# A graph network's setup stage: first-slot search on ScalarE, window slots in the order kept, split row loads, feature split behind the first one-hots

**Profiler page.** One profiled execution on the slowest core, in us unless ns is written; L12 is line 12 of the kernel. 1 busy time (PEld: TensorE's weight loads), 2 busy tenths in 40 slices (PEclk: granted clock), 3 DMA queues, 4 the chain that ended last, 5 costly groups with the idle time before them and its releaser, 6 DMA issues.

```text
span 1981.0 us, 42856 instructions
## 1 busy us (share of the span) xinstructions
PE 1488.9 (75%) x16090; PEld 1117.8 (56%) x16187; DVE 1227.1 (62%) x3817; ACT 353.5 (18%) x801; POOL 1132.3 (57%) x1090
## 2 busy tenths in 40 slices
PE   0742899679679899965777877778887887877786
PEld 0732556335477677743656655655665665665564
DVE  6986999550388889863544555554455455455554
ACT  5044555200022222230010000010000001000000
POOL 0400000880177777416777777777777777777773
PEclk9985899889859989976878888887788778888887
DMA  3200220023111111103232223222222223222221
GB/s 114 66 28 0 105 105 2 15 91 117 41 48 47 45 48 49 27 22 89 81 80 79 80 79 81 80 79 79 79 80 81 79 79 80 77 79 79 81 78 39
DMA packets 65584, 132.92 MB, mean 67 GB/s; under 512 B 20113, under 2 KB 45752, under 8 KB 64225
## 3 DMA queue, kind: packets, MB, share of 16 engines
q0 software_dynamic: 49216, 99.10, 18.8%
q1 hardware_dynamic: 16282, 32.55, 4.6%
HBM read 114.32 MB, written 17.24 MB: 66 GB/s over the span
## 4 chain that ended last, share of the span: by engine, by line
POOL 32%; PE 23%; issue 18%; DVE 17%; DMA 7%; ACT 2%; DVEq 1%; POOLq 1%; SPq 0%; ACTq 0%
POOL arena L567 26%; POOL H L543 6%; PE bank L1621 6%; PE bank L1463 6%; DMA arena<-table_scratch,arena 4%; DVE oh_words L854 4%; PE bank L1641 2%; PE bank L1624 1%; PE bank L1467 1%; DVE aggT L384 1%; PE bank L1440 1%; PE bank L1626 1%; DVE arena L711 1%; PE bank L1480 1%; DVE arena L1061 1%
## 5 line engine op out<-in xcount | busy, mean ns | idle before, releaser
L567 POOL DMA_INDIRECT arena<-table_scratch,arena x831 | 797.7, 960 | 268.7 <-issue 247.4
L1621 PE MATMUL bank<-arena 128*128 128x256 bf16 (+15 forms) x3369 | 591.3, 283 | 184.9 <-DVE arena L1043 121.3
L1624 PE MATMUL bank<-arena 128*128 128x48 bf16 x2493 | 508.0, 225 | 0.0
L1621 PEld LDWEIGHTS bank<-arena 128*128 128x128 bf16 x3369 | 314.0, 110 | 137.1 <-DMA arena<-table_scratch,arena 62.3
L1036 DVE TENSOR_TENSOR arena<-arena 128x80 bf16<-128x80 bf16 (+1 forms) x342 | 86.2, 293 | 379.7 <-PE bank L1626 379.6
L1624 PEld LDWEIGHTS bank<-arena 128*128 128x128 bf16 x2493 | 278.0, 112 | 1.3
L1463 PE MATMUL bank<-arena,H 128*128 128x400 bf16 x1200 | 235.5, 343 | 27.9 <-DVE H L386 27.9
L543 POOL DMA_INDIRECT H<-table_scratch,H x196 | 213.3, 1088 | 64.9 <-issue 53.9
L1323 ACT COPY arena<-bank 128x512 f32<-128x512 f32 x98 | 59.0, 602 | 883.4 <-PE bank L1626 883.4
L1040 DVE TENSOR_SCALAR arena<-iota_h,arena 128x256 bf16<-128x256 int16 x831 | 180.7, 294 | 0.0
L1463 PEld LDWEIGHTS bank<-arena,H 128*128 128x128 bf16 x1200 | 109.7, 100 | 102.6 <-DVE H L386 20.5
(11 more groups left out here) (258 smaller groups left out, 1827.1 us busy)
## 6 DMA issues: line engine op xcount, KB each, us to landing
arena<-table_scratch,arena POOLq DMA_INDIRECT x831
spill_scratch<-arena SPq DMA_DIRECT2D x4, 2500.0 KB, 7.8
arena<-spill_scratch SPq DMA_DIRECT2D x4, 2500.0 KB, 8.7
H<-table_scratch,H POOLq DMA_INDIRECT x196
table_scratch<-H SPq DMA_DIRECT2D x5, 480.0 KB, 2.9
table_scratch<-H SPq DMA_DIRECT2D x1, 1600.0 KB, 7.1
out_dram<-arena SPq DMA_DIRECT2D x24, 64.0 KB
edge_scratch<-arena SPq DMA_DIRECT2D x1, 1208.5 KB
```

Source lines behind the costliest of these rows:

```text
L567: g.indirect_dma_start(ring[:, n, :], None, table3, bass.IndirectOffsetOnAxis(ap=idxs[:, n:n + 1], axis=0)).then_inc(landed[n // RJ], 16)
L1621: t_.matmul(bank[q % 2][:, (a0 - q * QD) * R:(a1 - q * QD) * R], row, seg[:, (a0 - d0) * R:(a1 - d0) * R], start=False, stop=False, skip_g ...
L1624: t_.matmul(bank[2][:, 0:3 * P].rearrange("p (k d) -> p k d", d=P)[:, :, d0:d0 + RD], row, tim, start=False, stop=False, skip_group_check= ...
```

**Old kernel.**

| quantity | value |
|---|---|
| median of three runs | 1981.2 us (1980.96 to 1984.17) |
| profiled execution, its time | 1982.92 us |
| profiled execution, its span | 1981.0 us |
| busy PE / VectorE / ScalarE / GpSimd | 1488.9 / 1227.1 / 353.5 / 1132.3 us |
| VectorE busy, 0 to 55 us and 55 to 108 us | 35.27 and 52.45 us |
| VectorE busy, 168 to 192 us and 192 to 232 us | 22.82 and 39.97 us |
| granted TensorE clock, 168 to 192 us and 232 to 350 us | 0.55 and 1.00 |

**Reference program.**

```python
h = relu(layernorm(x))
x = x + L0(h)    # twice: h = segment_sum((h*out_norm @ W)[src], dst)*in_norm + b (relu between),
                 # then segment_sum(h[src]*eweight1, dst)
h = relu(layernorm(x))
x = x + L1(h)    # segment_sum by (dst, edge type), divided by counts, times 16 relation matrices;
                 # a part weighted by w = exp(-0.1*td)/sum, td = (max - time)/(max - min); layernorm
```

**Change tried.** All 27 counts go to ScalarE, which also makes the starts; these are written to memory and read back so that window (t, p) holds slot t*128 + p, with 128 partitions instead of 124. The two copies of edge weights go from ScalarE to GpSimd. The check that the destinations are sorted moves behind the packing. Each row load or store of 125 partitions becomes one of 120 and one of 5. The split into three parts takes four operations instead of five; the first split is done by VectorE for three pieces behind the first 16 batches of one-hots and by GpSimd for two pieces.

```diff
             ch.step(e.tensor_copy(H3[:, t0:t1, F:2 * F], r))
             ch.here()
-            ch.step(e.tensor_tensor(r, r, H3[:, t0:t1, F:2 * F], ALU.subtract))
-            ch.here()
-            return e.tensor_copy(H3[:, t0:t1, 2 * F:3 * F], r)
+            return e.tensor_tensor(H3[:, t0:t1, 2 * F:3 * F], r, H3[:, t0:t1, F:2 * F], ALU.subtract)
...
-            sp.dma_start(dst_rows[:, 0:EC], dst.rearrange("(p c) -> p c", p=EP)).then_inc(s_dst, 16)
+            def load_rows(to, of, done):
+                for p0, p1 in ((0, EP - 5), (EP - 5, EP)):
+                    sp.dma_start(to[p0:p1], of[p0:p1]).then_inc(done, 16)
+            load_rows(dst_rows[:, 0:EC], dst.rearrange("(p c) -> p c", p=EP), s_dst)
...
-            sp.wait_ge(s_ixw, 1)
+            sp.wait_ge(s_st, 1)
             sp.dma_start(start_dram.rearrange("(p j) -> p j", j=PD), st[:, 0:PD]).then_inc(s_sout, 16)
             sp.wait_ge(s_sout, 16)
+            sp.dma_start(startw, start_dram.rearrange("(t p o) -> p t o", p=P, o=WD)[:, :, 0],
+                         allow_slow_non_contiguous=True).then_inc(s_startw, 16)
...
+            for f, (rows, there) in enumerate(((ew1_rows, s_ew1), (ew_rows, s_ew))):
+                pool.wait_ge(there, 32)
+                g.tensor_copy(edge_rows[:, :, 1 + f].bitcast(F32), rows).then_inc(s_weights, 1)
             pool.wait_ge(s_ixw, 1)
-            pool.wait_ge(s_edges, 32)
+            pool.wait_ge(s_sorted, 1)
+            pool.wait_ge(s_edges, 48)
             for t in range(WT):
                 g.indirect_dma_start(win[:, t].rearrange("p c f -> p (c f)"), None, edge_dram,
-                                     bass.IndirectOffsetOnAxis(ap=ixw[0:PW, t:t + 1], axis=0)).then_inc(s_win, 16)
+                                     bass.IndirectOffsetOnAxis(ap=ixw[:, t:t + 1], axis=0)).then_inc(s_win, 16)
...
+                for i in (3, 4):
+                    pool.wait_ge(s_h, i + 1)
+                    split(early, g, i * TP, (i + 1) * TP).then_inc(s_h3q, 1)
                 relation_weights(Chain(pool, s_poolch))
...
-            for n, j in enumerate(SIDE):
-                if n > 1:
-                    dve.wait_ge(s_above, n - 1)
-                v.tensor_scalar(reach_b[:, n % 2], reach_d, float(j), None, ALU.is_lt, ALU.add,
-                                accum_out=cnt[:, j:j + 1]).then_inc(s_above, 1)
...
-            v.tensor_copy(ixw, st[:, 0:PD:WD]).then_inc(s_ixw, 1)
...
-            split_pieces(0)
...
             def fast_onehots():
-                with dve.Fori(0, NBATCH // 4) as b:
-                    for k in range(2):
-                        onehots_bf16(b * (2 * HB) + k * HB, k, b * 4 + (2 * k + 2))
+                first = GB // 4 - 1
+                for b0, b1 in ((0, first), (first, NBATCH // 4)):
+                    with dve.Fori(b0, b1) as b:
+                        for k in range(2):
+                            onehots_bf16(b * (2 * HB) + k * HB, k, b * 4 + (2 * k + 2))
+                    if b0 == 0:
+                        split_pieces(0)
...
-            a.copy(edge_rows[:, :, 1].bitcast(F32), ew1_rows).then_inc(s_weights, 1)
...
-            act.wait_ge(s_near, 1)
-            for j in range(SIDE[0]):
+            act.wait_ge(s_near, 2)
+            for j in range(PD + 1):
                 if j > 1:
                     act.wait_ge(s_below, j - 1)
                 a.activation(reach_a[:, j % 2], reach_d, ACT.Sign, bias=between[:, j:j + 1], scale=-1.0,
                              accum_out=cnt[:, j:j + 1]).then_inc(s_below, 1)
+            act.wait_ge(s_below, PD + 1)
+            a.activation(st, cnt, ACT.Identity, bias=reach0[:, 2:3], scale=0.5).then_inc(s_st, 1)
+            act.wait_ge(s_startw, 16)
+            a.copy(ixw, startw).then_inc(s_ixw, 1)
...
-                    a.copy(to[:, 0:NW - 1].rearrange("p (w t) -> p t w", t=WT)[:, t0:t0 + n, :],
-                           slots[:, :, 0:PW - 1]).then_inc(s_tpf, 1)
+                    w0, w1 = t0 * P, min((t0 + n) * P, NW)
+                    a.copy(to[:, w0:w1], bank[4 + u % 4][:, 0:w1 - w0]).then_inc(s_tpf, 1)
```

More of the change, by code:

```diff
@@ L59, in gnn_kernel @@
     PD = WD * WT
-    PW = -(-NW // WT)
     BW = 10
@@ L64, in gnn_kernel @@
     REACH = 1280
-    SIDE = range(16, PD + 1)
-    assert FIRSTS * GRAIN == EC and PD <= GRAIN // 4 and (PW - 1) * WT == NW - 1
+    assert FIRSTS * GRAIN == EC and PD <= GRAIN // 4 and NW <= WT * P
     NBATCH = NW // BW
@@ L174, in gnn_kernel @@
         st16 = sb("st16", [P, 1])
+        startw = sb("startw", [P, WT])
         ixw, ix16 = sb("ixw", [P, WT], I32), sb("ix16", [P, 1], I32)
@@ L216, in carve @@
             return v
-        dst_rows = carve([EP, EC + 1], I32, reset=True)
-        src_rows, typ_rows = (carve([EP, EC], I32) for _ in range(2))
+        src_rows, typ_rows = carve([EP, EC], I32, reset=True), carve([EP, EC], I32)
+        dst_rows = carve([EP, EC + 1], I32)
         ew1_rows = carve([EP, EC])
@@ L234, in gnn_kernel @@
         ohhi = carve([EP, 2, HCOL // 2, HH, 2], BF16)
-        win = carve([PW, WT, P, 3], I32, reset=True)
-        key_i, lo_i, ok_i = (carve([PW, WT, P], I32) for _ in range(3))
+        win = carve([P, WT, P, 3], I32, reset=True)
+        key_i, lo_i, ok_i = (carve([P, WT, P], I32) for _ in range(3))
         assert at[0] <= rows_end
@@ L244, in gnn_kernel @@
         ok16, tyf16 = low_i.bitcast(F32), dst_i.bitcast(F32)
-        run = aggT[0:RP, 0:RCAP * 3].bitcast(I32).rearrange("p (c f) -> p c f", f=3)
+        run_all = aggT[:, 0:RCAP * 3].bitcast(I32)
+        run = run_all[0:RP, :].rearrange("p (c f) -> p c f", f=3)
         AT = carve([P, 2, GROUP], reset=True)
@@ L289, in gnn_kernel @@
         ramp_i = oh_words[:, RC:RC + P].bitcast(I32)
-        spare = oh_words[:, RC + P:RC + P + 2 * REACH].bitcast(BF16).rearrange("p (a b c) -> p a b c", a=2, b=2)
-        reach_a, reach_b = spare[:, 0], spare[:, 1]
+        reach_a = oh_words[:, RC + P:RC + P + REACH].bitcast(BF16).rearrange("p (a c) -> p a c", a=2)
         basis_s = oh_words[:, 0:NB * F].rearrange("p (b f) -> p b f", f=F)
@@ L319, in gnn_kernel @@
         g_wr, g_poolch = sem("g_wr"), sem("g_poolch")
-        s_diag, s_firsts, s_ixr, s_reach, s_near, s_below, s_above, s_ixw, s_ix16 = (
-            sem(n) for n in ("diag", "firsts", "ixr", "reach", "near", "below", "above", "ixw", "ix16"))
+        s_diag, s_firsts, s_ixr, s_reach, s_near, s_below, s_st, s_sorted, s_ixw, s_ix16 = (
+            sem(n) for n in ("diag", "firsts", "ixr", "reach", "near", "below", "st", "sorted", "ixw", "ix16"))
         s_packed, s_weights, s_win, s_run, s_keys, s_cols16 = (
@@ L324, in gnn_kernel @@
         s_hoh, s_hmm, s_degT, s_degps = (sem(n) for n in ("hoh", "hmm", "degT", "degps"))
-        s_edges, s_sout, s_sin = sem("edges"), sem("sout"), sem("sin")
+        s_edges, s_sout, s_sin, s_startw = sem("edges"), sem("sout"), sem("sin"), sem("startw")
         s_dve = sem("dve")
@@ L340, in gnn_kernel @@
         v_landed = [sem(f"v_landed{i}") for i in range(VRING // RJ)]
-        s_poolsplit, s_h3p = sem("poolsplit"), sem("h3p")
+        s_poolsplit, s_poolsplit0, s_dvesplit0 = sem("poolsplit"), sem("poolsplit0"), sem("dvesplit0")
+        s_h3p, s_h3q = sem("h3p"), sem("h3q")
         s_hist, s_histps = sem("hist"), sem("histps")
@@ L383, in split @@
             ch.here()
-            ch.step(e.tensor_tensor(r, r, H3[:, t0:t1, F:2 * F], ALU.subtract))
-            ch.here()
-            return e.tensor_copy(H3[:, t0:t1, 2 * F:3 * F], r)
+            return e.tensor_tensor(H3[:, t0:t1, 2 * F:3 * F], r, H3[:, t0:t1, F:2 * F], ALU.subtract)
         @block.sync
         def _(sp):
-            sp.dma_start(dst_rows[:, 0:EC], dst.rearrange("(p c) -> p c", p=EP)).then_inc(s_dst, 16)
[L392 to L395, removed]
+            def load_rows(to, of, done):
+                for p0, p1 in ((0, EP - 5), (EP - 5, EP)):
+                    sp.dma_start(to[p0:p1], of[p0:p1]).then_inc(done, 16)
+            load_rows(dst_rows[:, 0:EC], dst.rearrange("(p c) -> p c", p=EP), s_dst)
+            load_rows(src_rows, src.rearrange("(p c) -> p c", p=EP), s_src)
+            load_rows(typ_rows, etype.rearrange("(p c) -> p c", p=EP), s_typ)
+            load_rows(ew1_rows, eweight1.rearrange("(p c) o -> p (c o)", p=EP), s_ew1)
+            load_rows(ew_rows, eweight.rearrange("(p c) -> p c", p=EP), s_ew)
             sp.wait_ge(s_ends, 1)
@@ L403, in _ @@
             sp.wait_ge(s_weights, 2)
-            sp.dma_start(edge_dram[0:E, :].rearrange("(p c) f -> p (c f)", p=EP),
-                         edge_rows.rearrange("p c f -> p (c f)")).then_inc(s_edges, 16)
+            for p0, p1 in ((0, EP - 5), (EP - 5, EP)):
+                sp.dma_start(edge_dram[0:E, :].rearrange("(p c) f -> p (c f)", p=EP)[p0:p1],
+                             edge_rows.rearrange("p c f -> p (c f)")[p0:p1]).then_inc(s_edges, 16)
```

(93 more changed lines are left out.)

**Forecast.** VectorE was taken to bound the opening before, the search chain after. Savings of 12, 7.5, 7.5, 3.2 and 0.8 us sum to 31, giving 1950 us, with 1939 to 1962 holding it 8 times in 10.

**After the run.** Change in run time: -1.7%.

The change makes the kernel faster: 1947.11 us (median of four runs, 1944.52 to 1949.09) against 1981.08 us for the kernel before, a ratio of 0.9828 with a 95% interval of 0.9809 to 0.9847. That is 34.0 us.

What follows compares the result with a forecast made beforehand.

Steps and rivals of the forecast that it cites:

- The sum, 31 us: Whole kernel: the savings forecast for the opening, the exponential's wait and the three splits, together 31 us.
- VectorE, busy without a break, bounds the opening before the change: Opening: packing, 11 first-slot counts and the histogram keep VectorE busy until it meets the reduced maximum at 107.55 us.
- The loads start the search earlier: Start of the opening: balanced row loads should start VectorE's packing earlier, with gathered destinations on ScalarE near 15 us.
- The counts become a chain that ends later than VectorE, so the histogram's earlier end is partly lost: Opening: 27 ScalarE counts, read-back and gathers reach the reduction near 96 us; VectorE idles from 80; 12 us saved, not 27.
- Contiguous slots shorten the wait for the exponential by 7.5 us: VectorE before scaling: ScalarE's copies into contiguous columns cut the 8.04 us wait to about 0.5.
- Moving the first split saves 7.5 us: Before the one-hots: split leaves, three pieces return later (10 us), GpSimd's two pieces delay VectorE about 3 us.
- One operation less is worth 0.8 us in the second split and 3.2 in the third: Later splits: 0.8 us on each of four VectorE pieces in the third; 0.8 in all in the second, tied to GpSimd.
- It ends slower if the read-back takes 40 us: Single-element read-back: gathers start near 100, reduction at about 130, total about 1985 us; chance of slower 0.03.

**Why the prediction was right, and which of its terms were mis-sized.**

The forecast was 1950 us with 1939 to 1962, and 1947.11 was measured. The main cause of the gain is the earlier end of the opening: VectorE reads GpSimd's reduction of the edge weights at 89.62 us instead of 107.55. With 125-row transfers, 11 counts on VectorE and the sorted check ahead of the packing put back together, this point went to 108.51 and the time to 1964.1, so about 17 of the 34 us come from these three edits. With the slots interleaved again alone the time was 8.5 us longer, with the first split put back ahead of the one-hots alone 0.7, less than the runs of one kernel differ by. Some 8 us are left. The operation dropped from each piece of the split accounts for about 7 of them in the traces (3.7, 1.0 and 2.3 us in the three splits), but no run put it back, so this share is read from rows and not shown by the time.

The sum, 31 us, came close to the 34 in part by luck: 17.9 us came at the reduction where 12 were forecast, while the moved split and the third split gave 3 us less than their terms.

- **VectorE, busy without a break, bounds the opening before the change.** It did set the time there, but it was not busy throughout. It stood idle for 11.95 us until a late column of destinations came, which the check that the destinations are sorted waits for, and made the relative destinations, on which the counts run, only behind that. The timeline of VectorE before (start us, length us; in the bracket the idle time and what ended it):

```profile
21.97 1.02 DVE L640 TENSOR_TENSOR arena<-arena 125x825 f32<-125x825 int32 x1 [11.95 <-DMA arena<-in_dst_dram]
...
25.22 0.89 DVE L651 TENSOR_SCALAR arena<-arena,target 128x1280 bf16<-128x1280 int32 x1
```

- **The loads start the search earlier.** The start came as forecast (14.13 us, near 15), but the forecast gave all of it to the loads and had no term for the move of the check. With 125-row transfers put back alone, the relative destinations came at 19.66 us, not at the 25.22 of before. With 125-row transfers and 11 counts on VectorE put back they came at 18.89, and with the check ahead of the packing as well at 26.19, behind 11.97 us of waiting.
- **The counts become a chain that ends later than VectorE, so the histogram's earlier end is partly lost.** Right. The histogram ended near 81 us and VectorE then waited 8.54 us. The size was off: I had 12 us saved and 17.9 came. I took 10 us for writing the starts, reading them back and casting them, an estimate with no row behind it; from the end of the starts at 51.84 to the first gather it took 4.8. And I took 35.4 us from first gather to reduction; it took 32.6. The 13 gathers together were 1.7 us shorter, since two of them fell behind the end of the histogram, where one takes 0.94 us instead of about 2, and GpSimd's idle time ahead of the reduction was 1.0 us shorter. These two terms were 8.0 us too long. Making the starts and the reduction itself, 0.3 and 0.4 us, were left out, and the sum of 96.7 was rounded down to 96, which leaves the 6 us.
- **Contiguous slots shorten the wait for the exponential by 7.5 us.** Right: 7.7 by the traces of before and after. With the slots interleaved again the wait returned at 8.30 us and the time was 1955.6, 8.5 more.
- **Moving the first split saves 7.5 us.** 5.3 us came, from the flag that chooses the fast path to the start of the first pass's last one-hots, and most of it not by the move. With the split put back ahead of the one-hots, in four operations a piece, 3.6 of these 5.3 us remained, the last one-hots came only 2.0 us later, and the time stayed at 1947.8. Five pieces less one operation of about 0.74 us each are 3.7 us, so the shortening gave more than the move. The delay was sized about right: I had put 3 us on VectorE's operations beside GpSimd's two pieces, and 3.5 came, as four of VectorE's subtractions took 1.19 to 1.97 us instead of 0.83. With it the three pieces that return took 13.43 us. Of the 2.2 us that were missing, 1.3 are a longer wait ahead of the first one-hots, 1.77 us against 0.49 before.
- **One operation less is worth 0.8 us in the second split and 3.2 in the third.** 1.0 and 2.3 came. In the second, VectorE moves in step with GpSimd's products, as forecast. The timeline of VectorE after shows one piece, then that of GpSimd the products beside it, then that of VectorE before the first subtraction of a piece:

```profile
353.45 0.81 DVE L378 CAST H<-H 128x640 bf16<-128x640 f32 x1
354.29 3.42 DVE L380 TENSOR_TENSOR aggT<-H 128x640 f32<-128x640 f32 x1
357.73 0.82 DVE L382 CAST H<-aggT 128x640 bf16<-128x640 f32 x1
358.59 4.15 DVE L384 TENSOR_TENSOR H<-aggT,H 128x640 bf16<-128x640 f32 x1
362.66 0.80 DVE L378 CAST H<-H 128x640 bf16<-128x640 f32 x1
```

```profile
352.92 4.10 POOL L530 TENSOR_TENSOR oh_words<-oh_words,compb 128x2048 f32<-128x2048 f32 x1
357.10 4.96 POOL L532 TENSOR_TENSOR Wr<-Wr,oh_words 128x2048 f32<-128x2048 f32 x1
```

```profile
395.39 2.56 DVE L380 TENSOR_TENSOR aggT<-H 128x640 f32<-128x640 f32 x1
```

A piece takes 9.21 us from its start to that of the next, and took 9.22 with five operations (394.55 to 403.77): the time set free went into the first subtraction, which grew from 2.56 to 3.42 us.

- **It ends slower if the read-back takes 40 us.** It took 4.2 us, for 1,664 single elements and the store ahead of them, so this case did not arise. Its sum was also short: from a first gather near 100 the 35.4 us used elsewhere give a reduction near 135, not 130, and a time near 1990.

Open is what the sorted check is worth in the whole time: it moves the opening by 5.4 us, but less than 2 us of that stood in the medians. In kernels that are alike there, the stretch from the second split to the third also differed from run to run by some 3 us, and the stretch from the third to the end by up to 3.8. The copies of the edge weights stayed on GpSimd in every run, so their move was not tested; after the change they ended at 12.7 us, before ScalarE's first count at 15.04.

**What to carry to other kernels.**

When an engine is relieved, follow the work that was given away to its end, and see what the relieved engine meets next: 15.5 us of counts taken off VectorE gave 7.7 at the reduction, because the same counts lengthened the chain that it waits for. A program's order can hold up a chain as much as its work does: an operation that waits for a late and unimportant transfer belongs behind those that start the long chain. And before an operation is removed, look whether its engine runs in step with another one; there the time that it leaves becomes waiting.

**What the runs showed of the hardware.**

GpSimd's first subtraction of the early split did not end while VectorE made one-hots. It took 9.77 us, from 151.49 to 161.26, after 7.60 us without work, and ended only when VectorE had gone over to its own split, whose first cast began at 159.92; the same operation takes 1.39 us a little later. VectorE's one-hots kept their 1.48 us in that run. In the two runs with 125-row transfers and 11 counts on VectorE put back, one-hots and GpSimd's subtractions took turns instead, at 2.00 us and 2.52 us. Who holds up whom is thus not the same in every run of this code, and what decides it stays open. The Trainium skill, "SBUF — State Buffer", section "SBUF: two separate sides", says that an operation of VectorE with two inputs in SBUF and one of GpSimd that reads SBUF exclude each other for the whole length of an instruction. The second split agrees with it: VectorE's subtractions, 0.83 us elsewhere, took 3.42 and 4.15 us and ended at 357.71 and 362.74, each 0.7 us behind the end of one of GpSimd's products (357.02 and 362.06), while its casts kept 0.82.
